# A graph attention layer: the first two groups' masks reach VectorE without the packed code

## The chip, the cores and the metric

The kernel runs on one core of a Trainium2 chip. Its engines run side by side and meet at semaphores: TensorE (PE: matrix products and transposes), VectorE (DVE), ScalarE (ACT), GpSimd (POOL) and SyncE (SP, which here only issues DMA transfers). The metric is the device time of one execution in microseconds (us); the median of three is quoted, the profile is of one more execution.

## The reference

For 8 graphs of 2048 nodes with 256 features, one layer of graph attention, a residual and a layer norm:

```
Wh = x @ W.T                          # 8 x 2048 x 256
s1, s2 = Wh @ a[:256], Wh @ a[256:]
e = leaky_relu(s1[:, :, None] + s2[:, None, :], 0.2)
e = where(adj > 0, e, -9e15)          # adj: 8 x 2048 x 2048 int32
out = layernorm(x + softmax(e, axis=-1) @ Wh)
```

## The kernel before

**Tiling.** A *tile* is 128 rows of x, 16 per graph. A *group* is 4 tiles (512 output rows, 32 groups in all). A *step* is one output tile: `s` counts 128 of them, four per group. A *quad* is a block of adjacency, 512 output rows by 512 columns, four per group: quad q of group G is loaded into slot q of `adj_q` (four slots of 1 MB).

**Tile work.** For tile n, TensorE transposes x (`x_tile`, L487, into bank `ps_x`), ScalarE takes the high half of it as fp16 (`x_high`, L617, into `xT`), VectorE the low half (`x_low`, L778). TensorE projects them (`project`, L494, six matmuls into `ps_w`). ScalarE makes two exponentials and the high half of the value (`values`, L625 to L630), VectorE its low half (`value_low`, L787). `ps_x`, `ps_w` and `xT` have two buffers each, so tile n + 2 waits for tile n.

**Mask, code, weights.** ScalarE turns a quad of int32 into bytes 0 or 1 in `mask` (L646; VectorE does so for the first two quads, L847). VectorE folds and packs a pair of quads into one code, one bit per quarter (L854, L862); TensorE transposes the code (`code_pair`, L512, into bank `ps_c`), and VectorE unpacks it into the bytes of `ps_e` (L873, L876). Then it multiplies the mask bytes by the larger of two words, in four operations of 128x512 (`weights`, L885, into `w`). One word is of the node (`words`), the other is the row of scores `s1r` of the group, the same on all partitions.

**The score rows.** Group 0's row comes by a transpose (L531) and a copy by ScalarE (L698). Each later group's row of 2 KB goes out to DRAM by a DMA that ScalarE issues (`store_row`, L637) and comes back to 128 partitions by a DMA that SyncE issues (L340), which waits for the store to land.

**Aggregation.** A step sums weights times values over 16 tiles: 16 pairs of matmuls (L502, L503) into one of two banks `acc`. ScalarE and VectorE then finish the row: `upper_half` (L660), `halves` (L815), the division and the residual `xr` (L828), the layer norm (L667, L680, and small operations of GpSimd).

**Order.** Every engine's list is written out. `first_batch` does tiles 0 to 15, with the masks, codes and weights of quads 0 to 3 between them at tile numbers that are written in the code. Then `group` runs 32 times. In step s TensorE does the transposes of tile s + 17, the projection of tile s + 16 and 16 pairs of matmuls; VectorE makes the weights of quad s + 4; ScalarE makes the mask of quad s + 7. TensorE's step s waits for `halves` of step s - 2 and for `x_low` of tile s + 16. In VectorE's step the weights stand behind the sums and `x_low`, and ahead of `value_low`. SyncE issues transfers in the order of its list, and a wait ahead of one holds all that follow: x groups 0 to 3, quads 0 to 3, x group 4, three more quads, x group 5, then the row of group 1, and so on. x group 3 first lands in a buffer of the residual, `xr[:, 1]`.

## Time and profile before

| | |
|---|---|
| median of 3 runs | 835.49 us (835.3 to 837.74) |
| the profiled execution | 836.37 us, span 834.6 us |
| TensorE busy | 806.4 us (97%) |
| VectorE busy | 758.5 us (91%) |
| ScalarE busy | 627.9 us (75%) |
| GpSimd busy | 195.6 us (23%) |
| read from memory | 176.16 MB, written 16.84 MB, 231 GB/s |

The span runs from the first to the last instruction; the 1.8 us beside it lie around the program. Busy shares are means over the span: the first 50 us, in which the first batch runs, look different from the rest, so the table by stretch and the order of time are the views to read. A duration in the order of time can overlap the next operation's start; what an operation costs in a row of others is the distance between two starts. A bracket behind a row names the idle time of that engine just before it and what ended it.

### The profile page before, as it was taken

To read this page: it belongs to the slowest core of one execution; us is meant where nothing else is said; L and a number is where in the kernel's file an instruction comes from. 1 tells how busy PE (TensorE), PEld (TensorE's weight loads), DVE (VectorE), ACT (ScalarE), POOL (GpSimd) and SP (SyncE) were. 2 spreads that over 40 slices of the span, in tenths; PEclk is the share of its full clock that TensorE was granted. 3 is DMA by queue.
4 is the path that set the end of the run, shared out by engine and by line. 5 is a ranking of instruction groups with operands and counts; after the bars stand their busy time and mean duration, and the time that the engine had idled before them with its cause. 6 is when DMAs were issued, how large, how long until landed. Compare 5 with 4: busy or idle time off the path is not lost.

```text
span 834.6 us, 16209 instructions
## 1 busy us (share of the span) xinstructions
PE 806.4 (97%) x5266; PEld 524.2 (63%) x5266; DVE 758.5 (91%) x1761; ACT 627.9 (75%) x1158; POOL 195.6 (23%) x741
## 2 busy tenths in 40 slices
PE   6579999999999999999999999999999999999996
PEld 4446666666666666666666666666666666666663
DVE  4789999999999999999999999999999999999972
ACT  4687878878788787787887887877878878777622
POOL 0002222222222222222222222222222222222222
PEclk9799999999999999999999999999999999999999
DMA  9699998888887888988888888878888777788301
GB/s 314 206 222 289 257 256 239 243 265 273 234 237 214 232 269 267 260 216 240 232 254 260 266 235 230 237 233 263 267 249 236 217 236 231 239 263 234 113 24 49
DMA packets 140005, 194.06 MB, mean 233 GB/s; under 512 B 21008, under 2 KB 70416, under 8 KB 139920
## 3 DMA queue, kind: packets, MB, share of 16 engines
q1 hardware_dynamic: 106640, 176.18, 72.3%
q10 hardware_dynamic: 33280, 16.84, 6.9%
q8 instruction: 42, 0.69, 0.4%
q14 instruction: 43, 0.35, 0.2%
HBM read 176.16 MB, written 16.84 MB: 231 GB/s over the span
## 4 chain that ended last, share of the span: by engine, by line
PE 93%; DVE 1%; ACT 0%; issue 0%; POOL 0%; POOLq 0%
PE acc L502 53%; PE acc L503 27%; PE ps_w L494 9%; PE ps_x L487 3%; PE ps_c L512 2%; DVE w L885 0%; ACT yb L680 0%; POOL rs L453 0%; DVE ps_e L876 0%; DVE st L970 0%; DVE z L815 0%; ACT upper L660 0%; POOLq L91 0%; DVE mv L972 0%; POOL ve L447 0%
## 5 line engine op out<-in xcount | busy, mean ns | idle before, releaser
L502 PE MATMUL acc<-v,w 128*128 128x512 f16 x2048 | 672.0, 379 | 0.5 <-DVE w L885 0.5
L503 PE MATMUL acc<-v,w 128*128 128x256 f16 x2048 | 558.1, 272 | 0.0
L885 DVE SCALAR_TENSOR_TENSOR w<-s1r,words,ps_e 128x512 f32<-128x512 f32 x512 | 348.3, 742 | 5.8 <-issue 0.4
L502 PEld LDWEIGHTS acc<-v,w 128*128 128x128 f16 x2048 | 200.2, 98 | 230.0 <-DVE w L885 0.7
L646 ACT ACTIVATE mask<-adj_q,consts 128x2048 uint8<-128x2048 int32 x126 | 326.3, 2590 | 5.0 <-issue 2.5
L503 PEld LDWEIGHTS acc<-v,w 128*128 128x128 f16 x2048 | 200.3, 98 | 23.7
L660 ACT ACTIVATE upper<-acc 128x256 f32<-128x256 f32 x128 | 49.0, 383 | 121.1 <-PE acc L503 121.1
L494 PE MATMUL ps_w<-wt_hl,xT 128*128 128x258 f16 x768 | 111.2, 282 | 4.6 <-DVE v L787 4.4
L434 POOL TENSOR_SCALAR ve<-ssq 128x1 f32<-128x1 f32 x127 | 24.2, 190 | 331.7 <-ACT sq L667 331.7
L876 DVE TENSOR_SCALAR ps_e<-ps_c,bits 128x256 int32<-128x256 int32 x192 | 98.7, 544 | 0.0
L815 DVE TENSOR_TENSOR z<-acc,upper 128x256 f32<-128x256 f32 x128 | 54.2, 423 | 43.4 <-ACT upper L660 40.2
L494 PEld LDWEIGHTS ps_w<-wt_hl,xT 128*128 128x128 f16 x768 | 76.8, 101 | 16.5 <-DVE xT L778 3.9
L667 ACT ACTIVATE sq<-yb,nmu 128x256 f32<-128x256 f32 x127 | 64.2, 506 | 27.5 <-ACT yb L680 16.7
L680 ACT ACTIVATE yb<-yb,nb,rs 128x256 f32<-128x256 f32 x128 | 75.1, 587 | 2.8 <-POOL nb L456 2.8
L438 POOL TENSOR_TENSOR rs<-ve,consts 128x1 f32<-128x1 f32 x127 | 69.6, 548 | 18.7
L787 DVE SCALAR_TENSOR_TENSOR v<-ps_w,dj,v 128x256 f16<-128x256 f32 x128 | 61.1, 478 | 3.6 <-ACT v L630 3.6
L828 DVE SCALAR_TENSOR_TENSOR yb<-z,rd,xr 128x255 f32<-128x255 f32 x128 | 61.5, 481 | 2.6
L427 POOL TENSOR_TENSOR tot<-sums,xr 128x1 f32<-128x1 f32 x127 | 24.1, 190 | 157.0 <-DVE yb L828 156.4
L630 ACT ACTIVATE v<-ps_w,dj 128x256 f16<-128x256 f32 x128 | 60.8, 475 | 0.0
L778 DVE SCALAR_TENSOR_TENSOR xT<-ps_x,xT 128x256 f16<-128x256 f32 x128 | 53.6, 418 | 7.9 <-ACT xT L617 7.2
L617 ACT ACTIVATE xT<-ps_x 128x256 f16<-128x256 f32 x128 | 48.7, 381 | 14.2 <-PE ps_w L494 10.9
L625 ACT ACTIVATE dj<-ps_w,consts 128x1 f32<-128x1 f32 x128 | 33.4, 261 | 27.6 <-PE ps_w L494 27.6
(72 smaller groups left out, 429.2 us busy)
## 6 DMA issues: line engine op xcount, KB each, us to landing
adj_q<-in_adj SPq DMA_DIRECT2D x128, 1024.0 KB, 11.6
xr<-in_x SPq DMA_DIRECT2D x33, 512.0 KB, 14.2
xg<-in_x SPq DMA_DIRECT2D x31, 512.0 KB, 9.2
out_y<-yb ACTq DMA_DIRECT2D x31, 512.0 KB, 13.7
s1r<-s_rows SPq DMA_DIRECT2D x31, 256.0 KB, 9.0
s_rows<-words ACTq DMA_DIRECT2D x31, 2.0 KB, 10.4
out_y<-yb ACTq DMA_DIRECT2D x1, 384.0 KB, 2.8
w_sb<-in_L_gnn_W SPq DMA_DIRECT2D x1, 256.0 KB, 2.8
```

The lines of the kernel that those rows point to most:

```text
L438: nc.gpsimd.tensor_tensor(rs[:, i:i + 1], ve[:, slot, row:row + 1], consts[:, 1:2], ALU.pow).then_inc(pool_chain, 1)
L494: mm = pe.matmul(ps_w[i][:, 0:PM], xT[:, i, xp, kb, :], wt_hl[:, wp, kb, :], start=(kb == 0 and xp + wp == 0), stop=(kb == KB - 1 and wp = ...
L502: pe.matmul(acc[c % 2][:], w_half[:, gpar, t, HIGH, rows], vt, start=(t == 0), stop=False)
L503: mm = pe.matmul(acc[c % 2][:, 0:D], w_half[:, gpar, t, LOW, rows], vt[:, 0:D], start=False, stop=(t == NT - 1))
L630: nc.scalar.activation(v[:, n // NT % 2, n % NT, HI], bank[:, NX:NX + D], ACT.Identity, scale=dj[:, i:i + 1]).then_inc(hi_ok, 1)
L646: nc.scalar.activation(bytes_of[:, slot * QC * R:(slot + 1) * QC * R].rearrange("p (j r) -> p r j", r=R), adj_q[:, slot], ACT.Sign, bias=c ...
L667: nc.scalar.activation(sq[:], yb[:, slot, row], ACT.Square, bias=nmu[:, slot, row:row + 1], accum_out=ssq[:, slot, row:row + 1]).then_inc( ...
L680: nc.scalar.activation(yb[:, slot, row], yb[:, slot, row], ACT.Identity, bias=nb[:, i:i + 1], scale=rs[:, i:i + 1]).then_inc(o_ok, 1)
L787: nc.vector.scalar_tensor_tensor(out=vt[:, LO], in0=ps_w[i][:, NX:NX + D], scalar=dj[:, i:i + 1], in1=vt[:, HI], op0=ALU.mult, op1=ALU.sub ...
L828: nc.vector.scalar_tensor_tensor(out=yb[:, self.slot, self.c, 0:D1], in0=z[:, 0:D1], scalar=rd[:, i:i + 1], in1=xr[:, self.slot, self.c, 0 ...
L876: last = nc.vector.tensor_scalar(edge_words[:, i], codeT[:, c // 2], bits[:, k:k + 1], bits[:, 0:1], ALU.logical_shift_right, ALU.bitwise_and)
L885: last = nc.vector.scalar_tensor_tensor(out=w[:, slot, c * TQ + j], in0=s1r[:, slot], scalar=words[:, (first + c) * TQ + j, 1:2], in1=edge ...
```

## The change

- Quads 0 to 7 (groups 0 and 1) get no code. TensorE transposes each quad's mask bytes as they are, four 128x128 blocks per quad (`first_edges`, into `ps_c` and `ps_e` in turn), and VectorE's weights read that bank. Quads 0 to 3 are transposed behind tiles 3, 4, 9 and 13, quads 4 to 7 at the head of steps 0 to 3. The code is made from quad 8 on; its counters are shifted by four pairs.
- VectorE's masks of quads 0 and 1 move from behind tiles 2 and 4 to ahead of tile 2's low half and behind tile 1. `first_weights` stay behind tiles 5, 8, 12 and 15.
- ScalarE's row stores of groups 1 and 2 move from behind tiles 8 and 12 to behind tiles 10 and 13, its masks of quads 5 and 6 from behind tiles 14 and 15 (before, one was between them) to behind tile 15 both.
- `xT` has three buffers instead of two.
- SyncE loads x groups and quads in turns, the residual x of group 0 with the first loads, and four instead of three quads of group 1 ahead of x group 5.

```diff
@@ -81,6 +81,8 @@
     STEPS = B * NT
     GROUPS = B * GN
     XS = 3
+    XT = 3
+    QD = 8
     assert GN == 4 and NT == 4 * TQ and GR == 512
 
     xf = x.rearrange("b n d -> (b n) d")
@@ -110,7 +112,7 @@
         xg = sb("xg", [P, XS, R, D])
         xr = sb("xr", [P, 2, R, D])
         wt_hl = sb("wt_hl", [P, 2, KB, PM], F16)
-        xT = sb("xT", [P, 2, 2, KB, P], F16)
+        xT = sb("xT", [P, XT, 2, KB, P], F16)
         yb = sb("yb", [P, 2, R, D])
         dj = sb("dj", [P, 2])
         qc = sb("qc", [P, STEPS, 2])
...
@@ -246,6 +249,7 @@
         edge_words = ps_e[:].bitcast(I32).rearrange("p (k w) -> p k w", k=2)
         edge_bytes = ps_e[:].bitcast(U8)
         HI, LO = 0, 1
+        first_bank = [ps_c, ps_e]
 
         block = ctx.enter_context(nc.Block())
 
@@ -264,7 +268,7 @@
                 self.s1_out = self.G < GROUPS - 3
 
                 self.split = self.G < GROUPS - 1
-                self.fold = c % 2 == 1 and self.s + 5 < STEPS
+                self.fold = c % 2 == 1 and self.s > 1 and self.s + 5 < STEPS
                 self.mask = self.s + 7 < STEPS
 
         def row_home(r):
@@ -320,12 +324,16 @@
                     sp.wait_ge(xT_ps, (X - (3 if X > 6 else 4)) * 4 + 4)
                 sp.dma_start(home, x_rows(X)).then_inc(signal, 16)
 
+            def load_residual(X):
+
+                sp.dma_start(xr[:, X % 2], x_rows(X)).then_inc(xr_in[X % 2], 16)
+
             for X in range(4):
                 load_x(X)
+                load_quad(0, X, 0)
+            load_residual(0)
+            load_x(4)
             for c in range(4):
-                load_quad(0, c, 0)
-            load_x(4)
-            for c in range(3):
                 load_quad(1, c, c + 1)
 
             def group(b, gp, gpar, par):
@@ -341,15 +349,15 @@
 
                 for c in range(4):
                     X, slot = (G + 2, 3) if c == 0 else (G + 3, c - 1)
-                    if X < GROUPS:
+                    if 1 < X < GROUPS:
 
                         load_quad(X, slot, G * 4 + c + 8)
-                    if c == 1 and G < GROUPS - 1:
+                    if c == 1 and 0 <= G < GROUPS - 1:
 
                         wait(sp, mean_ok, G * 4)
-                        if G < 1:
-                            sp.wait_ge(xT_ps, G * 4 + 16)
-                        sp.dma_start(xr[:, (gpar + 1) % 2], x_rows(G + 1)).then_inc(xr_in[(gpar + 1) % 2], 16)
+                        if G == 0:
+                            sp.wait_ge(xT_ps, NT)
+                        load_residual(G + 1)
 
             group(-1, 1, 1, 1)
             run(group)
@@ -487,11 +495,12 @@
                     mm = pe.transpose(ps_x[n % 2][:, kb * P:(kb + 1) * P], home[:, n % R, kb * P:(kb + 1) * P], ident[:])
                 mm.then_inc(xT_ps, 1)
 
-            def project(i):
-
+            def project(n):
+
+                i = n % 2
                 for kb in range(KB):
                     for xp, wp in PARTS:
-                        mm = pe.matmul(ps_w[i][:, 0:PM], xT[:, i, xp, kb, :], wt_hl[:, wp, kb, :],
+                        mm = pe.matmul(ps_w[i][:, 0:PM], xT[:, n % XT, xp, kb, :], wt_hl[:, wp, kb, :],
                                        start=(kb == 0 and xp + wp == 0), stop=(kb == KB - 1 and wp == 1))
                 mm.then_inc(wh_ps, 1)
 
@@ -506,12 +515,23 @@
 
             def code_pair(pair, half, unpacked):
 
-                wait(pe, code_ok, pair + 1)
-                wait(pe, edges_ok, unpacked)
+                if pair == QD // 2:
+                    pe.wait_ge(w_ok, QD - 1)
+                wait(pe, code_ok, pair - QD // 2 + 1)
+                wait(pe, edges_ok, unpacked - QD)
                 for i in range(2):
                     mm = pe.transpose(ps_c[:, (half * 2 + i) * P:(half * 2 + i + 1) * P],
                                       code[:, half, i * P:(i + 1) * P].bitcast(F32), ident[:])
                 mm.then_inc(codeT_ps, 1)
+
+            def first_edges(q):
+
+                pe.wait_ge(mask_ok, q + 1)
+                wait(pe, w_ok, q - 1)
+                for j in range(TQ):
+                    mm = pe.transpose(first_bank[q % 2][:, j * P:(j + 1) * P],
+                                      mask[:, (q % TQ * TQ + j) * P:(q % TQ * TQ + j + 1) * P], ident[:])
+                mm.then_inc(first_ps, 1)
 
             def first_batch():
 
@@ -523,16 +543,15 @@
                     if n + 2 <= NT:
                         x_tile(n + 2)
                     wait(pe, lo_ok, n - 1)
-                    project(n % 2)
+                    project(n)
+                    if n in (3, 4, 9, 13):
+                        first_edges((3, 4, 9, 13).index(n))
                     if n == 5:
 
                         pe.wait_ge(words_ok, 1)
                         for i in range(TQ):
                             mm = pe.transpose(acc[0][:, i * P:(i + 1) * P], words[:, i, 0:1].broadcast_to([P, P]), ident[:])
                         mm.then_inc(row_ps, 1)
-                        code_pair(0, 0, 0)
-                    if n == 10:
-                        code_pair(1, 1, 2)
 
             first_batch()
 
@@ -540,7 +559,9 @@
                 for c in range(4):
                     at = At(b, gp, gpar, c, par)
                     s, G, n, m = at.s, at.G, at.s + 16, at.s + 4
-                    if at.split and c % 2 == 0 and s > 0:
+                    if G == 0:
+                        first_edges(s + 4)
+                    if at.split and c % 2 == 0 and s > 2:
                         code_pair(G * 2 + 2 + c // 2, c // 2, m)
 
                     if at.xpose or at.proj:
@@ -550,11 +571,9 @@
                     if at.proj:
 
                         pe.wait_ge(lo_ok, n - 1)
-                        project(c % 2)
+                        project(n)
                     wait(pe, z_ok, s - 1)
                     for q in range(4):
-                        if s == 0 and q == 3:
-                            code_pair(2, 0, 4)
                         if c == 0:
                             pe.wait_ge(w_ok, G * 4 + q + 1)
                             pe.wait_ge(lo_ok, b * NT + q * TQ + TQ)
@@ -613,8 +632,8 @@
             def x_high(n):
 
                 act.wait_ge(xT_ps, n + 1)
-                wait(act, wh_ps, n - 1)
-                nc.scalar.activation(xT[:, n % 2, 0], ps_x[n % 2][:, 0:KB * P].rearrange("p (k o) -> p k o", k=KB),
+                wait(act, wh_ps, n - XT + 1)
+                nc.scalar.activation(xT[:, n % XT, 0], ps_x[n % 2][:, 0:KB * P].rearrange("p (k o) -> p k o", k=KB),
                                      ACT.Copy, scale=XW_SCALE).then_inc(xT_hi_ok, 1)
 
             def values(n):
@@ -641,7 +660,10 @@
 
                 slot = q % TQ
                 act.wait_ge(adj_in[slot], (q // TQ + 1) * 16)
-                wait(act, code_ok, (q - TQ) // 2 + 1)
+                if q < QD + TQ:
+                    wait(act, first_ps, q - TQ + 1)
+                else:
+                    act.wait_ge(code_ok, (q - TQ - QD) // 2 + 1)
                 act.wait_ge(mask_ok, q)
                 nc.scalar.activation(
                     bytes_of[:, slot * QC * R:(slot + 1) * QC * R].rearrange("p (j r) -> p r j", r=R),
@@ -696,10 +718,12 @@
 
                         act.wait_ge(row_ps, 1)
                         nc.scalar.activation(s1r[:, 0], acc[0][:], ACT.Copy).then_inc(s1_in[0], 16)
-                    if n in (8, 12):
-                        store_row(n // 4 - 1)
-                    if n in (5, 8, 12, 14, 15):
-                        mask_quad((5, 8, 12, 14, 15).index(n) + 2)
+                    if n in (10, 13):
+                        store_row((10, 13).index(n) + 1)
+                    if n in (5, 8, 12):
+                        mask_quad((5, 8, 12).index(n) + 2)
+                mask_quad(5)
+                mask_quad(6)
 
             first_batch()
 
...
@@ -857,15 +881,15 @@
 
             def pack(pair, half):
 
-                wait(dve, folded, pair + 1)
-                wait(dve, codeT_ps, pair - 1)
+                wait(dve, folded, pair + 1 - QD // 2)
+                wait(dve, codeT_ps, pair - 1 - QD // 2)
                 nc.vector.scalar_tensor_tensor(out=code[:, half], in0=quarters[:, half, 2],
                                                scalar=bits[:, 2:3], in1=quarters[:, half, 0],
                                                op0=ALU.logical_shift_left, op1=ALU.bitwise_or).then_inc(code_ok, 1)
 
             def unpack(c, pair, m):
 
-                wait(dve, codeT_ps, pair + 1)
+                wait(dve, codeT_ps, pair + 1 - QD // 2)
                 wait(dve, w_ok, m)
                 for i in range(2):
                     k = c % 2 * 2 + i
@@ -879,41 +903,36 @@
 
             def weights(c, m, slot, first):
 
-                wait(dve, edges_ok, m + 1)
+                if m < QD:
+                    wait(dve, first_ps, m + 1)
+                else:
+                    wait(dve, edges_ok, m - QD + 1)
+                edges = first_bank[m % 2][:].bitcast(U8) if m < QD else edge_bytes
                 wait(dve, words_ok, first + c + 1)
                 for j in range(TQ):
                     last = nc.vector.scalar_tensor_tensor(out=w[:, slot, c * TQ + j], in0=s1r[:, slot],
                                                           scalar=words[:, (first + c) * TQ + j, 1:2],
-                                                          in1=edge_bytes[:, j * GR:(j + 1) * GR],
+                                                          in1=edges[:, j * GR:(j + 1) * GR],
                                                           op0=ALU.max, op1=ALU.mult)
                 last.then_inc(w_ok, 1)
 
-            def first_quad(q):
-
-                unpack(q, q // 2, q)
+            def first_weights(q):
+
                 dve.wait_ge(s1_in[0], 16)
                 weights(q, q, 0, 0)
 
             def first_batch():
 
+                first_mask(0)
                 for n in range(NT):
+                    quad = (5, 8, 12, 15).index(n) if n in (5, 8, 12, 15) else None
                     if n + 2 <= NT:
                         x_low(n + 2)
                     value_low(n)
-                    if n == 2:
-                        first_mask(0)
-                    if n == 4:
+                    if quad is not None:
+                        first_weights(quad)
+                    if n == 1:
                         first_mask(1)
-                        fold(0, 0)
-                        pack(0, 0)
-                    if n == 9:
-                        fold(1, 1)
-                        pack(1, 1)
-                    if n == 15:
-                        fold(2, 0)
-                        pack(2, 0)
-                    if n in (5, 8, 12, 15):
-                        first_quad((5, 8, 12, 15).index(n))
 
             first_batch()
 
@@ -948,7 +967,7 @@
                         pack(pair, pair % 2)
                     if rows.on:
                         rows.residual()
-                    if at.split:
+                    if at.split and m >= QD:
                         unpack(c, at.G * 2 + 2 + c // 2, m)
                     if s > 2:
                         check(s - 3)
```

On TensorE, from tile 7's transposes to tile 8's, before. `L487` is an x transpose, `L494` a projection, `L531` the transposes of group 0's words, `L512` a code pair:

```order
L487 MATMUL ps_x<-ident,xg 128x128 [waits xT_ok]
L487 MATMUL ps_x<-ident,xg 128x128
L494 MATMUL ps_w<-wt_hl,xT 128x258 [waits lo_ok]
L494 MATMUL ps_w<-wt_hl,xT 128x258 x5
L531 MATMUL acc<-ident,words 128x128 [waits words_ok]
L531 MATMUL acc<-ident,words 128x128 x3
L512 MATMUL ps_c<-ident,code 128x128 [waits code_ok]
L512 MATMUL ps_c<-ident,code 128x128
L487 MATMUL ps_x<-ident,xg 128x128 [waits x_in2,xT_ok]
L487 MATMUL ps_x<-ident,xg 128x128
```

and now; `L495`, `L503` and `L553` are the first three of these, `L532` is `first_edges`:

```order
L532 MATMUL ps_e<-ident,mask 128x128 [waits mask_ok]
L532 MATMUL ps_e<-ident,mask 128x128 x3
L495 MATMUL ps_x<-ident,xg 128x128 [waits xT_ok]
L495 MATMUL ps_x<-ident,xg 128x128
L503 MATMUL ps_w<-wt_hl,xT 128x258 [waits lo_ok]
L503 MATMUL ps_w<-wt_hl,xT 128x258 x5
L553 MATMUL acc<-ident,words 128x128 [waits words_ok]
L553 MATMUL acc<-ident,words 128x128 x3
L495 MATMUL ps_x<-ident,xg 128x128 [waits x_in2,xT_ok]
L495 MATMUL ps_x<-ident,xg 128x128
```

The code pair, which waited for VectorE's packed code, no longer stands between the words and tile 8; the mask of quad 1 is transposed ahead of tile 7, and by its place it waits for that mask alone.

On SyncE, from the first x groups to the row of group 1 (`L340`), before. `L321` loads an x group, `L314` a quad:

```order
L321 DMA xg<-in_x 128x4x256 x3
L321 DMA xr<-in_x 128x4x256
L314 DMA adj_q<-in_adj 128x4x512 x4
L321 DMA xg<-in_x 128x4x256 [waits xT_ps]
L314 DMA adj_q<-in_adj 128x4x512 [waits mask_ok] x3
L321 DMA xg<-in_x 128x4x256 [waits xT_ps]
L340 DMA s1r<-s_rows 128x512 [waits s1_out1]
L314 DMA adj_q<-in_adj 128x4x512 [waits mask_ok] x2
```

and now, from quad 2 on; `L325`, `L318`, `L329` (the residual) and `L348` (the row):

```order
L318 DMA adj_q<-in_adj 128x4x512
L325 DMA xr<-in_x 128x4x256
L318 DMA adj_q<-in_adj 128x4x512
L329 DMA xr<-in_x 128x4x256
L325 DMA xg<-in_x 128x4x256 [waits xT_ps]
L318 DMA adj_q<-in_adj 128x4x512 [waits mask_ok] x4
L325 DMA xg<-in_x 128x4x256 [waits xT_ps]
L348 DMA s1r<-s_rows 128x512 [waits s1_out1]
L318 DMA adj_q<-in_adj 128x4x512 [waits mask_ok] x3
```

The residual x of group 0 and one more quad stand ahead of the row's load and its wait; three quads stand behind it, and the next x group follows them.

## Rows read from the trace of the kernel before

**Rows 1.** Table by stretch: busy time and instructions per engine, TensorE clock, DMA share, GB/s.
```profile
30.00:40.00 10.00, 3.86 (x23) 2.98 (x22) 6.46 (x13) 5.11 (x13) 0.00 (x0) 0.66 0.26 77
...
60.00:800.00 740.00, 739.97 (x4879) 480.14 (x4877) 703.47 (x1620) 579.93 (x1045) 184.54 (x696) 1.00 0.83 241
```

**Rows 2.** TensorE in order of time: start, duration, line, operands; idle before, its releaser.
```profile
22.11 0.44 PE L512 MATMUL ps_c<-ident,code 128*128 128x128 f32 x2 [2.04 <-DVE code L862]
...
22.61 1.48 PE L494 MATMUL ps_w<-wt_hl,xT 128*128 128x258 f16 x6
23.88 0.63 PE L487 MATMUL ps_x<-ident,xg 128*128 128x128 f32 x2
...
36.78 0.69 PE L512 MATMUL ps_c<-ident,code 128*128 128x128 f32 x2 [6.14 <-DVE code L862]
...
46.57 1.45 PE L494 MATMUL ps_w<-wt_hl,xT 128*128 128x258 f16 x6 [3.64 <-DVE v L787]
...
49.53 0.58 PE L502 MATMUL acc<-v,w 128*128 128x512 f16 x1
...
54.52 0.39 PE L502 MATMUL acc<-v,w 128*128 128x512 f16 x1 [0.51 <-DVE w L885]
...
55.83 0.38 PE L487 MATMUL ps_x<-ident,xg 128*128 128x128 f32 x2
56.05 0.82 PE L494 MATMUL ps_w<-wt_hl,xT 128*128 128x258 f16 x6
56.71 0.38 PE L502 MATMUL acc<-v,w 128*128 128x512 f16 x1
```

**Rows 3.** ScalarE in order of time, same columns; ACTq is its DMA issue.
```profile
16.48 0.38 ACT L617 ACTIVATE xT<-ps_x 128x256 f16<-128x256 f32 x1 [0.23 <-PE ps_w L494]
...
17.75 0.38 ACT L617 ACTIVATE xT<-ps_x 128x256 f16<-128x256 f32 x1 [0.23 <-PE ps_w L494]
...
21.15 2.59 ACT L646 ACTIVATE mask<-adj_q,consts 128x2048 uint8<-128x2048 int32 x1
...
28.75 2.72 ACTq L637 DMA_DIRECT2D s_rows<-words  x1
31.58 2.56 ACT L646 ACTIVATE mask<-adj_q,consts 128x2048 uint8<-128x2048 int32 x1 [2.35 <-issue]
34.01 0.35 ACT L617 ACTIVATE xT<-ps_x 128x256 f16<-128x256 f32 x1
...
34.92 0.39 ACT L617 ACTIVATE xT<-ps_x 128x256 f16<-128x256 f32 x1
...
66.05 2.60 ACT L646 ACTIVATE mask<-adj_q,consts 128x2048 uint8<-128x2048 int32 x1 [1.84 <-DMA adj_q<-in_adj]
```

**Rows 4.** VectorE in order of time, from 55.74 us.
```profile
55.74 2.72 DVE L885 SCALAR_TENSOR_TENSOR w<-s1r,words,ps_e 128x512 f32<-128x512 f32 x4
58.38 0.47 DVE L787 SCALAR_TENSOR_TENSOR v<-ps_w,dj,v 128x256 f16<-128x256 f32 x1
```

**Rows 5.** SyncE's DMA issues in order of time.
```profile
39.09 0.35 SPq L340 DMA_DIRECT2D s1r<-s_rows  x1
```

**Rows 6.** DMA issues, 28.5 to 29 us: count, KB, us to landing.
```profile
s_rows<-words ACTq DMA_DIRECT2D x1, 2.0 KB, 10.3
```

**Rows 7.** All DMA from 39 to 50 us.
```profile
DMA packets 1467, 1.85 MB, mean 168 GB/s; under 512 B 561, under 2 KB 570, under 8 KB 1467
...
s1r<-s_rows SPq DMA_DIRECT2D x1, 256.0 KB, 5.8
s_rows<-words ACTq DMA_DIRECT2D x1, 2.0 KB, 12.7
```

**Rows 8.** DMA issues from 56 to 59 us.
```profile
s1r<-s_rows SPq DMA_DIRECT2D x1, 256.0 KB, 16.6
s_rows<-words ACTq DMA_DIRECT2D x1, 2.0 KB, 14.4
```

**Rows 9.** DMA issues of the whole span, median us to landing.
```profile
s1r<-s_rows SPq DMA_DIRECT2D x31, 256.0 KB, 9.0
```

5 lines of the change are left out of this document (3 added, 2 removed).

## The prediction

> **What bounds the kernel now.** I read the table of stretches first. Between 60 and 800 us TensorE is busy 739.97 of 740 us [rows 1]: nothing that only frees another engine there can move the end, and only an instruction added to or taken from TensorE counts. What is left is the start. From 30 to 40 us TensorE is busy 3.86 of 10 us and its granted clock averages 0.66 [rows 1]. The order of time on TensorE then says where the start ends: the first aggregation matmul runs at 49.53 us [rows 2], and behind it there is one wait worth naming, 0.51 us at 54.52 for the weights of quad 3. So the time is the moment of that first matmul plus an almost rigid tail. (A quad is one block of 512 x 512 adjacency; quads 0 to 3 feed steps 0 to 3, quads 4 to 7 steps 4 to 7; a step is 128 rows of one output.)
>
> Ahead of 49.53 us three waits of TensorE stand out [rows 2]: 2.04 and 6.14 us for a packed code (the operation on `code`), and 3.64 us for a value of tile 13 that VectorE could write only when ScalarE was through a mask. The 6.14 us has a further cause in ScalarE's order: issuing the first row store takes 2.72 us, the mask of quad 3 starts 2.35 us late behind it, and that mask is what the code waits for [rows 3].
>
> **What goes.** Codes of quads 0 to 7 (fold, pack, unpack) are not made. TensorE's two code waits, 2.04 + 6.14, go with them: the new transposes wait only for a mask, and the mask that each takes was made at least four tiles earlier (quads 2, 3), or earlier on VectorE (quads 0, 1). The wait of 3.64 us goes because the masks of quads 5 and 6 move behind tile 15. The third buffer for transposed x lets ScalarE run one tile ahead; I cost it at nothing, since pitches below are measured with two. Waits of one engine are not simply subtracted, as the next engine's limit takes their place; so I add up the new start along the engine that is late next.
>
> **The new start.** That is ScalarE, in whose order three masks still stand between tiles (after 5, 8 and 12). It begins mask 2 at 21.15 us [rows 3]; I keep that, as VectorE's first two masks now come earlier while TensorE gains two groups of four transposes ahead of it. From there:
> - masks 2, 3, 4: 3 x 2.43 (31.58 to 34.01 [rows 3]) = 7.3
> - tiles 6 to 13, the last one that the first aggregation waits for through the pair of banks: tiles that queued up during a mask go at 0.91 (34.01 to 34.92), the others at 1.27 (16.48 to 17.75) [rows 3]: 5 x 0.91 + 3 x 1.27 = 8.4
> - two row stores, now after tiles 10 and 13: 2.35 for the first, as in the trace, and about 0.4 for the second = 2.7
> - VectorE's half of tile 13's value, 0.5 (the operation of 0.47 in [rows 4])
> - TensorE: two projections, two x transposes (0.22 and 0.66 per tile, from the starts 55.83, 56.05 and 56.71 [rows 2]) and four mask transposes at 0.11: 0.66 + 0.44 + 0.22 + 0.66 = 2.0
>
> Sum 42.0 us, 7.5 earlier than 49.53. Bounds: 39.7 if the first store issues like later ones; with TensorE at half clock in its last part (a projection then takes 1.27 instead of 0.66, starts 22.61 and 23.88 [rows 2]) 44; and if every tile goes at half clock, 1.7 a tile with its two transposes, 8 x 1.7 = 13.6 in place of 8.4 and 4.0 in place of 2.0 put the start at 49, no gain. I take 42.0.
>
> **What is added to the dense part.** Steps 0 to 3 get four groups of four transposes, and lose two pairs of code transposes: 12 more at 0.11 (half of 0.22) = 1.3 us. The 0.51 us for quad 3 goes: its weights (2.72 [rows 4]) start right behind tile 15 and are ready before the fourth quarter of step 0. Net gain so far 7.5 - 1.3 + 0.5 = 6.7 us.
>
> The Trainium skill, "TensorE: Matmul & The Clock Gate", Part 4 (PE-mode transpose), gives about 275 ns for one transpose inside a kernel. By that the 12 would cost 3.3 us and the net would be 4.7. The rows here have two in 0.22 us back to back, so the sum keeps 1.3.
>
> **What is late next: the second score row.** Group 1's weights need the row of scores of x group 1. ScalarE stores it to DRAM, SyncE waits for the store and loads it back broadcast. Before, the load was issued at 39.09 [rows 5] and took 5.8 us [rows 7], so the row was there at about 45 us, against a use at 55.74 [rows 4]: 10 us of cover. The change eats that cover from both ends: the use moves 7.5 us earlier, and the store moves from tile 8 to tile 10. Its issue comes at 21.15 + 2.43 + (2 x 0.91 + 1.27) + 2.43 + 2 x 0.91 = 30.9 us. Store to landing was 10.3 us with the queues running empty [rows 6], 12.7 with adjacency loads beside it [rows 7], 14.4 at most [rows 8]. Now loads are beside it (quads 5 to 7 and an x group), so I take 12.7: 43.6 us. Load to landing was 5.8 us alone [rows 7], 16.6 beside loads [rows 8], 9.0 in the median of 31 [rows 9]. Few loads are open then, the second store's writes are: 9.0. The row is there at 52.6 us.
>
> VectorE's order makes that felt. The weights of quad 4 are queued ahead of step 0's sums and of tile 18's low half: 2.72 [rows 4] and three short operations, each priced as the first of them, 0.47 [rows 4], 4.1 in all, so tile 18 is ready at 56.7. TensorE wants it for step 2. Step 0's aggregation starts at 42.0 and takes 5.4 (from 49.53 to 55.83, less the wait of 0.51 and a code pair of about 0.4 [rows 2]); step 1 takes 0.44 + 0.88 + 5.4 = 6.7; with four mask transposes, 0.44, TensorE comes to tile 19's transposes, which wait for tile 18, at 54.6. Stall 2.1 us. The same order delays the transposes of quad 6, which now wait for the weights of quad 4; they lie inside that stall. After it VectorE has a lighter step than before (no unpack) and catches up by step 4.
>
> Below it lies a second cover. ScalarE's masks of quads 8 to 10 wait for loads which SyncE issues behind the row load. In the trace mask 9 already waited 1.84 us for its quad [rows 3], and from 39 to 50 us, with a row store and a row load among them, the queues moved only 168 GB/s [rows 7]. Quad 7 and the first residual x are now ahead of the row load, 1.5 MB less behind it. I cost this at nothing; if that cover is gone, TensorE loses another 1 to 3 us at steps 3 and 4.
>
> **The sum.** 6.7 - 2.1 = 4.6 us. The profiled execution took 836.37 us (span 834.6, 1.8 around it), 0.9 above the median of 835.49. 836.37 - 4.6 = 831.8 for an execution like that; against the median **830.9 us**.
>
> **Rivals.**
> - *The row is in time.* If store and load take 10.3 and 5.8 us, it lands at 47.0, earlier than the 50.5 from which it decides, and nothing stalls: 6.7 us, 828.8; with a first store that issues in 0.4 us, 9 us, 826.5. For it: these are the trace's own first store and load. Against: they ran with the queues idle. A page makes this case too: the Trainium skill, "DMA: Bandwidth & Descriptors", section "Anatomy of one DMA", puts a transfer at 2.0 us plus its bytes over 436 GB/s, which would have the row at some 36 us. The trace does not agree, with 10.3 us for a store of 2 KB.
> - *The start does not come earlier than about 47 us.* TensorE at half clock (0.66 of full in the worst stretch, [rows 1]) paces the tiles at 1.7: gain about 1.5, 834. For it: with fewer long waits the work is still thin; against: the two longest waits, next to which the slow rows stand, are those that go.
> - *Slower: the row is late.* With the longest pair of the trace, 14.4 and 16.6 [rows 8], it lands at 61.9; tile 18 is ready at 66.0, TensorE stalls 11.4 us at step 2, and then runs its first work at half clock as it did after 3.64 us idle (1.45 for six matmuls at 46.57 [rows 2]), some 1.7 us more: 13.1 against 6.7, that is 842. It takes back the whole gain from a landing at 57, and is slower by more than 0.3% from 59.7. For it: that pair ran beside just such loads. Against: fewer loads are open at 44 us here.
>
> **How the numbers follow.** Forecast (830 to 833) 0.42; row in time 0.30; start not earlier 0.16; row late 0.12. A measurement can tell about 0.3%, 2.5 us. Faster than 833.0: 0.40 + 0.30 + 0.02 = 0.72. Slower than 838.0: 0.10, from the late row and a little of the thin start; same 0.18. The range takes in the case without any stall at its low end and half of the late row's at its high end: 826.3 to 836.5; the forecast's own range is 830 to 833.
>
> **What would show it.** Right: no code wait on TensorE before the first aggregation matmul, and that matmul at 40 to 44 us; a wait of VectorE's weight operation for the row load at step 0, and one of TensorE at step 2, of 1 to 5 us; from 100 us on the same dense TensorE. Wrong: the first aggregation after 46 us; no wait at step 2, or one above 6 us; waits of masks for loads that reach TensorE; waits of TensorE past step 8.

## The result: 7.7 us faster, with the start earlier than forecast and part of it given back

The changed kernel takes 827.88 us (median of 4 runs, 826.52 to 828.43) against 835.61 us for the kernel before in the same comparison: a ratio of 0.9901, interval 0.9883 to 0.9919. The forecast was 830.9. The sign was right and the time lies inside the stated range of 826.3 to 836.5, but 3 us below the forecast and below the 830 to 833 that the forecast itself allowed. It lies inside the rival "the row is in time" (826.5 to 828.8). The profiled execution took 827.56 us, its span 825.7; the span before was 834.6, so 8.9 us went.

The table by stretch of the changed kernel answers to [rows 1], with the same columns (TensorE, weight loads, VectorE, ScalarE, GpSimd, granted clock, DMA share, GB/s):

```profile
30.00:40.00 10.00, 7.52 (x63) 5.86 (x61) 8.31 (x18) 9.40 (x22) 0.98 (x5) 1.00 0.92 234
60.00:800.00 740.00, 738.20 (x4861) 478.00 (x4859) 698.87 (x1609) 577.24 (x1044) 184.24 (x696) 1.00 0.82 240
```

From 30 to 40 us TensorE is busy 7.52 us instead of 3.86, at a granted clock of 1.00 instead of 0.66. From 60 to 800 us it now misses 1.8 us of the 740; before it missed 0.03. That second row is where a part of the gain went. TensorE in order of time (start, duration, line, operands, idle before and releaser) shows both ends; it answers to [rows 2]:

```profile
36.37 0.82 PE L503 MATMUL ps_w<-wt_hl,xT 128*128 128x258 f16 x6 [2.25 <-DVE v L811]
37.03 0.60 PE L532 MATMUL ps_c<-ident,mask 128*128 128x128 f32 x4
...
38.35 0.38 PE L511 MATMUL acc<-v,w 128*128 128x512 f16 x1
...
43.55 0.60 PE L532 MATMUL ps_e<-ident,mask 128*128 128x128 f32 x4
43.98 0.38 PE L495 MATMUL ps_x<-ident,xg 128*128 128x128 f32 x2
...
50.06 0.60 PE L532 MATMUL ps_c<-ident,mask 128*128 128x128 f32 x4
50.80 0.44 PE L495 MATMUL ps_x<-ident,xg 128*128 128x128 f32 x2
...
70.16 0.44 PE L495 MATMUL ps_x<-ident,xg 128*128 128x128 f32 x2 [0.24 <-DVE xT L802]
...
78.01 0.41 PE L523 MATMUL ps_c<-ident,code 128*128 128x128 f32 x2 [1.55 <-DVE ps_e L900]
```

The first aggregation matmul runs at 38.35 us, 11.2 earlier than 49.53. No wait for a code stands ahead of it any more, but one of 2.25 us for a value does, at 36.37. Behind it four mask transposes take 0.43 (43.55 to 43.98). At 50.06 they are followed after 0.74 instead, 0.3 of idle at step 2. Then come 0.24 at step 5 and 1.55 at step 6. So the account of the span is 11.2 for the start, plus 0.5 for quad 3's wait that is gone, less 0.9 for eight more transposes (8 x 0.11) and 2.1 for the three new waits: 8.7. Eight and not twelve, because the group of quad 4 runs at 37.03, ahead of the first aggregation matmul, and is part of the start. That leaves 0.2 of the 8.9 unexplained, and I do not assign it.

ScalarE in order of time answers to [rows 3]:

```profile
20.09 2.58 ACT L668 ACTIVATE mask<-adj_q,consts 128x2048 uint8<-128x2048 int32 x1
...
29.63 0.42 ACTq L656 DMA_DIRECT2D s_rows<-words  x1
...
32.22 2.59 ACT L668 ACTIVATE mask<-adj_q,consts 128x2048 uint8<-128x2048 int32 x1
...
50.83 2.60 ACT L668 ACTIVATE mask<-adj_q,consts 128x2048 uint8<-128x2048 int32 x1 [2.58 <-DMA adj_q<-in_adj]
...
58.18 2.59 ACT L668 ACTIVATE mask<-adj_q,consts 128x2048 uint8<-128x2048 int32 x1 [3.11 <-DMA adj_q<-in_adj]
...
65.53 2.58 ACT L668 ACTIVATE mask<-adj_q,consts 128x2048 uint8<-128x2048 int32 x1 [2.62 <-DMA adj_q<-in_adj]
```

The issue of the first row store takes 0.42 us where it took 2.72. The masks of quads 8, 9 and 10 now wait for their loads, 8.3 us in sum; before, these three waited 2.5 us, 1.84 of it for quad 9. VectorE, SyncE and the DMA view show how this travels. VectorE in order of time (answering to [rows 4]):

```profile
46.97 2.72 DVE L913 SCALAR_TENSOR_TENSOR w<-s1r,words,ps_c 128x512 f32<-128x512 f32 x4 [3.10 <-DMA s1r<-s_rows]
...
60.80 0.75 DVE L878 SCALAR_TENSOR_TENSOR mask<-mask,bits 128x512 int32<-128x512 int32 x1 [2.04 <-ACT mask L668]
...
69.35 0.43 DVE L839 TENSOR_TENSOR z<-acc,upper 128x256 f32<-128x256 f32 x1 [2.69 <-ACT upper L682]
```

SyncE's DMA issues in order of time (answering to [rows 5]):

```profile
28.88 0.63 SPq L325 DMA_DIRECT2D xg<-in_x  x1
42.41 0.35 SPq L348 DMA_DIRECT2D s1r<-s_rows  x1
42.80 4.28 SPq L318 DMA_DIRECT2D adj_q<-in_adj  x3
```

And the DMA view from 42.3 to 42.6 us (KB, us from issue to landing; answering to [rows 7]):

```profile
s1r<-s_rows SPq DMA_DIRECT2D x1, 256.0 KB, 4.5
```

SyncE issues the row load at 42.41, the moment at which the store of 29.63 has landed (12.8 us), and has issued nothing since 28.88. The row lands 4.5 us later, at 46.9, and VectorE has waited 3.10 us for it. Behind it stand the loads of quads 8 to 10, so their masks are late, VectorE's fold (60.80) and sum (69.35) wait for ScalarE, and 1.55 us of it reach TensorE at 78.01.

### The profile page after: what moved, and what is told of

The parts are those of the page before. It is cut to its first block, busy times and chain, and to the rows that moved or that the text cites. A ratio compares the mean times of both kernels' runs of the same rounds, so it can differ in the third digit from the quotient of the medians.

```text
span 825.7 us, 16224 instructions
## 1 busy us (share of the span) xinstructions
PE 805.3 (98%) x5290; PEld 524.9 (64%) x5290; DVE 746.0 (90%) x1737; ACT 626.9 (76%) x1158; POOL 194.7 (24%) x741
## 4 chain that ended last, share of the span: by engine, by line
PE 90%; DVE 1%; issue 0%; ACT 0%; POOL 0%; POOLq 0%; DVEq 0%
PE acc L511 51%; PE acc L512 26%; PE ps_w L503 8%; PE ps_x L495 3%; PE ps_c L523 2%; DVE w L913 0%; DVE ps_e L900 0%; DVE z L839 0%; DVE mask L878 0%; ACT yb L702 0%; POOL rs L461 0%; DVE st L989 0%; DVE ps_e L897 0%; DVE v L811 0%; ACT upper L682 0%
## 5 line engine op out<-in xcount | busy, mean ns | idle before, releaser
L512 PE MATMUL acc<-v,w 128*128 128x256 f16 x2048 | 558.1, 273 | 0.0
L913 DVE SCALAR_TENSOR_TENSOR w<-s1r,words,ps_e 128x512 f32<-128x512 f32 x496 | 337.4, 742 | 4.8
L512 PEld LDWEIGHTS acc<-v,w 128*128 128x128 f16 x2048 | 200.1, 98 | 23.6
L503 PE MATMUL ps_w<-wt_hl,xT 128*128 128x258 f16 x768 | 108.3, 278 | 2.8 <-DVE v L811 2.8
L900 DVE TENSOR_SCALAR ps_e<-ps_c,bits 128x256 int32<-128x256 int32 x180 | 92.6, 545 | 0.0
L503 PEld LDWEIGHTS ps_w<-wt_hl,xT 128*128 128x128 f16 x768 | 75.5, 99 | 13.5 <-DVE xT L802 2.5
L495 PE MATMUL ps_x<-ident,xg 128*128 128x128 f32 x248 | 48.9, 281 | 4.8 <-DVE xT L802 2.5
```

Source lines behind the costliest of these rows:

```text
L495: mm = pe.transpose(ps_x[n % 2][:, kb * P:(kb + 1) * P], home[:, n % R, kb * P:(kb + 1) * P], ident[:])
L503: mm = pe.matmul(ps_w[i][:, 0:PM], xT[:, n % XT, xp, kb, :], wt_hl[:, wp, kb, :], start=(kb == 0 and xp + wp == 0), stop=(kb == KB - 1 and ...
L512: mm = pe.matmul(acc[c % 2][:, 0:D], w_half[:, gpar, t, LOW, rows], vt[:, 0:D], start=False, stop=(t == NT - 1))
L900: last = nc.vector.tensor_scalar(edge_words[:, i], codeT[:, c // 2], bits[:, k:k + 1], bits[:, 0:1], ALU.logical_shift_right, ALU.bitwise_and)
L913: last = nc.vector.scalar_tensor_tensor(out=w[:, slot, c * TQ + j], in0=s1r[:, slot], scalar=words[:, (first + c) * TQ + j, 1:2], in1=edge ...
```

## The experiments

Every kernel below is an edit of the changed kernel. Times are medians; each ratio is to the kernel before, with its interval. "Start" is the time of the first aggregation matmul in the profiled execution (38.35 in the changed kernel, 49.53 before). Row references [rows n] are to the kernel before.

**1. Everything but the codes.** The order moves stay; quads 0 to 7 are packed, turned and unpacked as codes again.

```diff
-                    if n in (3, 4, 9, 13):
-                        first_edges((3, 4, 9, 13).index(n))
+                        code_pair(0, 0, 0)
+                    if n == 10:
+                        code_pair(1, 1, 2)
...
-                    if G == 0:
-                        first_edges(s + 4)
+                        if s == 0 and q == 3:
+                            code_pair(2, 0, 4)
```

> The changed kernel with the packed codes of the first two groups put back; loads in turns, early masks, late row stores, masks behind tile 15 and the third xT buffer stay. Theory A (the codes are what held the start): VectorE gets fold, pack and unpack of quads 0 to 5 back, about 7.7 us of work ahead of the first aggregation, and TensorE its waits for code; that matmul comes at 44 us or later instead of 38.35, time 832 or more. Theory B (the new order of loads, masks and stores is what brought the start forward): at 41 us or earlier, time 830 or less.

Measured: 834.37, ratio 0.9986 (0.9974 to 0.9999), start 46.23. TensorE in order of time:

```profile
34.04 0.69 PE L518 MATMUL ps_c<-ident,code 128*128 128x128 f32 x2 [3.62 <-DVE code L870]
...
43.61 1.11 PE L500 MATMUL ps_w<-wt_hl,xT 128*128 128x258 f16 x6 [3.65 <-DVE v L795]
...
53.09 0.39 PE L508 MATMUL acc<-v,w 128*128 128x512 f16 x1 [1.99 <-DVE w L893]
```

The order moves alone bring the start 3.3 us forward. Then TensorE waits 1.99 us, where it waited 0.51 before, for the weights of a quad that still comes through a code. Without the mask transposes nearly nothing of the gain is there.

**2. The mask transposes alone.** Loads, places of masks and stores, and two xT buffers as in the kernel before.

```diff
-    XT = 3
+    XT = 2
...
-                load_quad(0, X, 0)
-            load_residual(0)
-            load_x(4)
...
+                load_quad(0, c, 0)
+            load_x(4)
+            for c in range(3):
...
+                    if n in (8, 12):
+                        store_row((8, 12).index(n) + 1)
+                    if n in (5, 8, 12, 14, 15):
+                        mask_quad((5, 8, 12, 14, 15).index(n) + 2)
...
+                    if n == 2:
+                        first_mask(0)
+                    if n == 4:
+                        first_mask(1)
```

> The kernel before with the codes of the first two groups replaced by transposes of the mask bytes, and nothing else moved. Theory A: the first aggregation comes at 42 us or earlier, but quad 7 is loaded behind the row again, so ScalarE waits for it; time 829 to 832. Theory B: the first aggregation at 46 us or later, time 833 or more.

Measured: 836.34, ratio 1.0028 (1.0005 to 1.0051), start 47.55. My theory that this part alone carries the gain fell; the rival with a start of 46 or more fits. TensorE in order of time:

```profile
17.23 0.66 PE L532 MATMUL ps_c<-ident,mask 128*128 128x128 f32 x4 [1.39 <-DVE mask L869]
...
21.70 0.66 PE L532 MATMUL ps_e<-ident,mask 128*128 128x128 f32 x4 [2.93 <-DVE mask L869]
...
44.00 1.45 PE L503 MATMUL ps_w<-wt_hl,xT 128*128 128x258 f16 x6 [2.24 <-DVE v L809]
```

The waits for a code became waits for VectorE's masks (1.39 and 2.93), because these are still written behind tiles 2 and 4. So 2.0 us of start from this part, 3.3 from the other, and 11.2 from both: the parts need each other. Some of the 11.2 is TensorE's clock: from 36.80 to 39.40 us the changed kernel runs at a granted clock of 1.00, while it is 0.54 here from 44.10 to 47.50, 0.58 in experiment 1 from 43.60 to 46.20, and 0.50 in the kernel before from 46.60 to 49.50, so near the lower of its two levels, 1.2 GHz. All four stretches stand behind a wait for a value, of 2.2 to 3.7 us.

**3. The old load order and the old places of VectorE's masks.**

```diff
-                first_mask(0)
                 for n in range(NT):
...
+                    if n == 2:
+                        first_mask(0)
+                    if n == 4:
+                        first_mask(1)
```

and SyncE's order of loads as in experiment 2.

> The changed kernel with the old order of loads (x groups first, three quads of group 1 ahead of the row, residual behind it) and VectorE's masks at their old places. If the loads matter behind the start (my reading: quad 7 and the residual would land after the row, and the mask of quad 7 is due at about 44 us): the first aggregation within 2 us of 38.35, waits of ScalarE for quads 7 to 9 of 5 us or more in a piece, TensorE waits of 2 to 4 us more at steps 1 to 6, time 830 to 833. If only the start counts and loads are covered: 828 to 829.

Measured: 838.97, ratio 1.0034 (1.0023 to 1.0045), start 44.56. The start is 6.2 us later than in the changed kernel, where I had expected it within 2 us, and the time is above the 830 to 833 that I had written. TensorE has the same two mask waits as in experiment 2 (1.39 and 2.60); some 1.6 of the 6.2 us is its clock, 0.54 from 41.60 to 44.50. Then quad 7, issued behind the row load again, is late. ScalarE, then TensorE:

```profile
56.98 2.56 ACT L668 ACTIVATE mask<-adj_q,consts 128x2048 uint8<-128x2048 int32 x1 [7.64 <-DMA adj_q<-in_adj]
...
60.60 0.44 PE L495 MATMUL ps_x<-ident,xg 128*128 128x128 f32 x2 [3.73 <-DVE xT L802]
```

With loads and VectorE's masks left where they were, the rest of the change makes the kernel 0.3% slower than before. Moving them is a condition of the gain; how it divides between the loads and the masks was not tested.

**4. Masks 5 and 6 back behind tiles 14 and 15.**

```diff
-                    if n in (5, 8, 12):
-                        mask_quad((5, 8, 12).index(n) + 2)
-                mask_quad(5)
-                mask_quad(6)
+                    if n in (5, 8, 12, 14, 15):
+                        mask_quad((5, 8, 12, 14, 15).index(n) + 2)
```

> The changed kernel with the masks of quads 5 and 6 back behind tiles 14 and 15. If ScalarE's order sets the start (theory of the prediction): mask 5 (2.45 us) stands ahead of tile 15 whose projection the first aggregation follows, the start moves by 2 to 2.5 us and the time to about 830. If ScalarE has slack there: 828 or less, and quads 9 and 10 are asked for earlier, which might take 1 us off the waits for them.

Measured: 826.54, ratio 0.989 (0.9872 to 0.9908), start 40.33. The start is 2.0 us later, but not because of the moved mask: mask 5 begins at 37.06, behind the value for which TensorE waits, and no wait of TensorE follows. TensorE, from that wait to the start:

```profile
36.78 1.45 PE L503 MATMUL ps_w<-wt_hl,xT 128*128 128x258 f16 x6 [2.26 <-DVE v L809]
...
40.33 0.38 PE L511 MATMUL acc<-v,w 128*128 128x512 f16 x1
```

The wait ends 0.4 us later than in the changed kernel (36.37), and the same work behind it takes 3.55 us instead of 1.98: the granted clock is 0.50 from 36.80 to 39.40 us, the 1.2 GHz level, where the changed kernel has 1.00, after the same idle time (2.26 and 2.25). Why the clock fell in one and not in the other is open. So ScalarE had slack here, as the second of the two expectations has it, and this run does not show that the place of masks 5 and 6 sets the start. The time is no longer for the later start. Behind the start TensorE has no wait, and ScalarE's masks of quads 8 to 10 wait 4.1 us in place of 8.3:

```profile
51.50 2.61 ACT L668 ACTIVATE mask<-adj_q,consts 128x2048 uint8<-128x2048 int32 x1 [2.20 <-DMA adj_q<-in_adj]
...
57.70 2.61 ACT L668 ACTIVATE mask<-adj_q,consts 128x2048 uint8<-128x2048 int32 x1 [1.94 <-DMA adj_q<-in_adj]
```

From the start to the end the span is 784.8 us here and 787.4 in the changed kernel. So the last 2 us of start that the changed kernel gains are given back at these loads. The interval overlaps that of the changed kernel, so this is the lowest median, not a proven improvement.

**5 and 6. Quad 8's load, and then those of quads 8 and 9, ahead of the row load.** The natural cure for late masks.

```diff
                 if G + 6 < GROUPS:
                     load_x(G + 6)
+                if G < 0:
+                    load_quad(2, 0, 5)
```

> The changed kernel with quad 8's load moved ahead of the load of group 1's row in SyncE's list. Theory (what is left after the start is that SyncE stands at the row's wait from 29.5 to 42.4 us while the queues run empty from 36 us, and quads 8 to 10 then come late): quad 8 lands near 39 instead of 50.8, the masks' waits of 2.58 and 3.11 us shrink, TensorE's wait of 1.55 us at 78 goes at least in part; time 826 to 827.5. Rival (the quads' own transfer limits, not the wait ahead of them): same waits, 828. Second rival: quad 8 delays the row and TensorE stalls at step 2: 829 or more.

> As the one with quad 8 moved, and quad 9 as well ahead of the row. Quad 9's slot is free when mask 5 is made, at about 40.5 us, so SyncE still reaches the row before its store lands at 42.4. Theory: masks 8 and 9 wait for no load, TensorE waits for nothing after the first aggregation but the few tenths at step 2; time 825.5 to 827. Rival: quad 9's transfer runs beside the row's load, which then takes 9 us or more instead of 4.5; VectorE's wait for the row grows from 3.1 to 7 us or more and TensorE stalls 3 us or more at step 2: 828.5 or more.

Measured: 834.58, ratio 0.9987 (0.9978 to 0.9996), and 837.63, ratio 1.0026 (1.0017 to 1.0035). The starts are 40.23 and 40.11; what is lost is lost behind them. Of the first of the two, in this order: SyncE's issues, VectorE, TensorE:

```profile
35.17 0.54 SPq L318 DMA_DIRECT2D adj_q<-in_adj  x1
42.52 0.35 SPq L350 DMA_DIRECT2D s1r<-s_rows  x1
...
55.17 2.72 DVE L915 SCALAR_TENSOR_TENSOR w<-s1r,words,ps_c 128x512 f32<-128x512 f32 x4 [10.32 <-DMA s1r<-s_rows]
...
58.04 1.09 PE L534 MATMUL ps_c<-ident,mask 128*128 128x128 f32 x4 [5.93 <-DVE w L915]
```

and the DMA view for 35.1 to 35.9 us of that kernel, with the quad and the second row store (KB, us to landing):

```profile
adj_q<-in_adj SPq DMA_DIRECT2D x1, 1024.0 KB, 19.2
s_rows<-words ACTq DMA_DIRECT2D x1, 2.0 KB, 19.1
```

The row load is issued at the old moment, so the first store is not late. But quad 8 takes 19.2 us, with the row stores open beside it, the row lands right behind it (12.6 us instead of 4.5), and TensorE waits 5.93. With two quads ahead VectorE waits 13.69 and TensorE 8.52. This is what the prediction's third rival describes, a late row; the order of the loads decides whether it comes.

**7. Row stores back behind tiles 8 and 12.**

```diff
-                    if n in (10, 13):
-                        store_row((10, 13).index(n) + 1)
+                    if n in (8, 12):
+                        store_row((8, 12).index(n) + 1)
```

> The changed kernel with the row stores back behind tiles 8 and 12. Theory (a store takes some 12.8 us wherever it is, and all that SyncE has behind it moves with it): issue about 3.5 us earlier, at 26, the row's load at 39, quads 8 to 10 some 3 us earlier, VectorE's wait for the row gone; the 1.8 us of TensorE's waits behind the start go; if the issue takes 0.4 us, time 826 to 827; if it takes 2.7 us at that place as in the kernel before, mask 3 and the start come 2.3 us later and the time is 827.5 to 829.

Measured: 829.73, ratio 0.9931 (0.9917 to 0.9944), start 43.13. ScalarE, then TensorE:

```profile
25.44 3.42 ACTq L656 DMA_DIRECT2D s_rows<-words  x1
28.96 2.56 ACT L668 ACTIVATE mask<-adj_q,consts 128x2048 uint8<-128x2048 int32 x1 [3.04 <-issue]
...
32.26 0.69 PE L495 MATMUL ps_x<-ident,xr 128*128 128x128 f32 x2 [4.90 <-DVE xT L802]
```

The long issue is back, 3.42 us, with the wait of the mask behind it, and the start is 4.8 us later, not the 2.3 that I had written for a long issue: behind its wait of 4.90 us TensorE runs at a granted clock of 0.53 from 32.30 to 36.50, near the 1.2 GHz level. The time is only 1.9 us longer, still above the 827.5 to 829 expected. Behind the start TensorE has no wait, and the span from there to the end is 784.8 us, as in experiment 4.

**8. Row stores later, behind tiles 12 and 14.**

```diff
-                    if n in (10, 13):
-                        store_row((10, 13).index(n) + 1)
+                    if n in (12, 14):
+                        store_row((12, 14).index(n) + 1)
```

> The changed kernel with the row stores behind tiles 12 and 14. Theory (the row was just in time: TensorE needs it at 46.9 by the prediction's working with the measured start, it landed at 46.94): store issued at about 32, landed at 45, row there at 49.5; TensorE stalls 2.5 to 3 us at step 2 and the quads come 3 us later too, waits at steps 5 and 6 of 3 us or more; time 830.5 to 833. Rival (the row had slack of 3 us or more): 828.

Measured: 828.70, ratio 0.9922 (0.9908 to 0.9935), start 38.58. The 830.5 to 833 that I expected of it missed: the store is issued 2.3 us later (31.91), but lands in 12.2 us and the row load in 3.6, so the row is there at 47.7 and not at 49.5, and VectorE waits 3.63 in place of 3.10. TensorE pays in full for what is left of the delay. In order of time:

```profile
50.60 0.63 PE L532 MATMUL ps_c<-ident,mask 128*128 128x128 f32 x4
...
51.57 0.44 PE L495 MATMUL ps_x<-ident,xg 128*128 128x128 f32 x2 [0.34 <-DVE xT L802]
```

Step 1 takes 6.83 us (43.77 to 50.60) instead of 6.51 (43.55 to 50.06 in the changed kernel), and from 50.60 to 51.57 it takes 0.97 where four transposes take 0.43: 0.9 us lost at step 2 instead of 0.3. The row came 0.8 later and the start 0.2, so the row had no slack; it was the load that was short.

**9. Two xT buffers instead of three.**

```diff
-    XT = 3
+    XT = 2
```

> The changed kernel with two xT buffers instead of three, so that each tile's conversion waits for the projection one tile earlier again. Theory A (the third buffer is not what brings the start): TensorE's first aggregation matmul within 1 us of the 38.35 of the changed kernel, time 827 to 829. Rival B (the third buffer is needed to run the fillers of the first batch beside the mask transposes): start 40.5 or later, with a TensorE wait for xT behind one of the mask groups, time 829 to 832.

Measured: 828.76, ratio 0.9912 (0.9891 to 0.9934), start 39.66. The start is 1.3 us later, between what the two theories wrote, the time within what the runs can tell apart, and no wait for xT shows behind a group of mask transposes. ScalarE waits for a projection again, 0.56 us at 25.72 and at 31.64, which it does not do there in the changed kernel. So the third buffer, which the prediction costed at nothing, is worth up to 1.3 us of start in this pair of profiles; in the time no difference can be told.

**10. Each mask transpose of steps 0 to 3 issued twice.**

```diff
-                for j in range(TQ):
+                for j in [j for j in range(TQ) for _ in range(2 if q > 3 else 1)]:
```

> The changed kernel with each mask transpose of steps 0 to 3 issued twice, 16 transposes more on TensorE where it waits for nearly nothing. Theory A (a transpose back to back costs 0.11 us, as four of them 0.44 apart in the trace show): 1.8 us more, less up to 1 us that falls into the 1.6 us at 78.0 where TensorE waits in the changed kernel: 828.5 to 830. Rival B (each costs the 0.275 us of the Trainium skill's page on TensorE's matmul and clock gate, PE-mode transpose): 4.4 us more, 831 to 833.

Measured: 827.37, ratio 0.9902 (0.9878 to 0.9925). A group of eight lasts 1.04 us where one of four lasts 0.60:

```profile
44.27 1.04 PE L532 MATMUL ps_e<-ident,mask 128*128 128x128 f32 x8
```

Four more cost 0.44, so one costs 0.11 us. The Trainium skill, "TensorE: Matmul & The Clock Gate", Part 4, has about 275 ns for one inside a kernel. The trace agrees with that as the length of one: the transposes of x and of codes between 60 and 800 us last 273 ns each in the mean. In a row they overlap, so 0.11 is the price of one more, and rival B took a length for a price. But the time did not rise by the 1.8 us that sixteen of them cost, nor reach the 828.5 to 830 that I had written. The interval alone, some 2 us each way, would not settle that; the profile does better: its span is 825.2 against 825.7, and TensorE has no wait behind the start (39.07, with the four extra transposes of quad 4 ahead of it), while the masks of quads 8 to 10 still wait 2.52, 2.46 and 2.28 for their loads. The extra work took the place of the waits. So up to about 80 us the loads pace the changed kernel, and some 2 us of TensorE's work or start are free there.

**11. As 5, with the second row store moved behind mask 6.** It asks whether the second store was what held quad 8.

```diff
-                    if n in (10, 13):
-                        store_row((10, 13).index(n) + 1)
+                    if n == 10:
+                        store_row(1)
...
                 mask_quad(6)
+                store_row(2)
```

> Quad 8's load ahead of the score row's load, and the second row store moved behind masks 5 and 6 after tile 15, so that only the first 4-byte store is in flight beside quad 8. Theory A (it was the second store, issued behind quad 8's 512 KB, that crawled with it and held the row to 55): quad 8 lands at 44 or earlier, the row by 49, ScalarE's wait for quad 8 falls from 2.6 us to under 1, time 826 to 828.5. Rival B (one such store beside a load is enough): quad 8 at 50 or later, row at 50 or later, time 832 or more.

Measured: 835.42, ratio 0.9995 (0.9982 to 1.0008), start 40.66. ScalarE's issue of that store, SyncE's of the quad and of the row load, then VectorE and TensorE:

```profile
41.93 0.38 ACTq L658 DMA_DIRECT2D s_rows<-words  x1
...
35.52 0.54 SPq L318 DMA_DIRECT2D adj_q<-in_adj  x1
42.65 0.35 SPq L350 DMA_DIRECT2D s1r<-s_rows  x1
...
54.74 2.72 DVE L916 SCALAR_TENSOR_TENSOR w<-s1r,words,ps_c 128x512 f32<-128x512 f32 x4 [9.56 <-DMA s1r<-s_rows]
...
57.60 1.08 PE L534 MATMUL ps_c<-ident,mask 128*128 128x128 f32 x4 [5.06 <-DVE w L916]
```

The theory that only the second store does it fell in its numbers: quad 8 (1024 KB, not the 512 of the expectation) landed at 53.3, 17.8 us after its issue, the row at 54.7, as the rival had it. The second store was issued at 41.93, earlier than I had meant, so that from there both were open. But the queues were slow ahead of it: 82 GB/s from 36 to 38 us, 99 from 38 to 40 and 133 from 40 to 42, with the first store and the last parts of quad 7 and of x group 5 open beside quad 8. So the second store is not needed for a slow load. That the first one is the cause is not shown, as no run leaves it out; quads 5 and 6 landed at 31.4 and 34.1, 2.7 us apart, and the first store was issued at 30.31. Which of the two holds the row is not shown either.

**12. Experiments 4 and 8 together.**

```diff
+                    if n in (12, 14):
+                        store_row((12, 14).index(n) + 1)
+                    if n in (5, 8, 12, 14, 15):
+                        mask_quad((5, 8, 12, 14, 15).index(n) + 2)
```

> Masks 5 and 6 back behind tiles 14 and 15, and the row stores behind tiles 12 and 14. Theory A (the loads of quads 8 to 10 bind the time between 50 and 80 us whichever way the start moves by 2 us): start 39 to 41, time 826 to 828, equal to masks 5 and 6 moved alone (826.5). Rival B (the start counts by itself, and both edits add up or cancel as single terms): earlier store issue means less or more of the start, 829 or later, or below 825.5.

Measured: 829.04, ratio 0.9918 (0.9897 to 0.994), start 40.91. The theory's 826 to 828 missed by a microsecond. The store is issued at 32.57, the row load takes 6.4 us (43.97 to 50.4), VectorE waits 6.16 and TensorE twice, 0.50 and 0.34. The start is at the lower clock again (0.53 from 37.30 to 40.90). Experiment 8 had a shorter row load, 3.6 us, and that is not a property of the order. No version ran faster than the changed kernel by more than the runs can tell; that of experiment 4 has the lowest median.

## Why the prediction was right or wrong

**The start came earlier than the sum, along the path that the sum took.** It was to come at 42.0 and came at 38.35, ahead of the 40 to 44 that would show the prediction right. TensorE waits for no code ahead of it, and the stretch from 30 to 40 us is denser, at a granted clock of 1.00. Two items of the sum were mis-sized. The first store was entered at 2.35 "as in the trace" and its issue took 0.42, which is 1.9 of the 3.65; the prediction had this as its lower bound (39.7, where its own 0.4 for a short issue gives 40.1) and chose the wrong end. Mask 2 was kept at 21.15 and began at 20.09, another 1.1; with two xT buffers it begins at 20.73 (experiment 9). The rest, 0.7, is spread over the tiles. TensorE's last part was entered at 2.0 and took 1.98, at full clock; in experiments 4, 5, 11 and 12 it ran at 0.50 to 0.54 and took 3.5 to 3.6, so that this term came out is luck in part. With the store's issue at 3.42 the start is at 43.13 (experiment 7).

**One wait that was to go stayed.** The prediction says that the 3.64 us for tile 13's value go because masks 5 and 6 move. 2.25 us of it are still there, at 36.37. ScalarE before shows why:

```profile
41.54 2.56 ACT L646 ACTIVATE mask<-adj_q,consts 128x2048 uint8<-128x2048 int32 x1
...
44.52 0.48 ACT L630 ACTIVATE v<-ps_w,dj 128x256 f16<-128x256 f32 x1
...
45.83 2.58 ACT L646 ACTIVATE mask<-adj_q,consts 128x2048 uint8<-128x2048 int32 x1
```

Mask 5 begins at 45.83, when ScalarE was through with tile 13's value (44.52). Mask 4 (41.54) is ahead of that value, and so it is in the changed kernel. The sum took no harm, since it ran along ScalarE with mask 4 in it.

**The step that failed is the row of scores.** Forecast: store issued at 30.9, 12.7 us to land, row load 9.0, row there at 52.6, a stall of 2.1 us at step 2. Measured: 29.63, 12.8, 4.5, and 46.9, with 0.3 at step 2. The store's duration was right to 0.1. The load was entered at the median of the whole span, 9.0 [rows 9], where the row taken under like conditions, few loads open, was 5.8 [rows 7], and the text had said that few loads are open then. The wait of VectorE for the row did come (3.10), as forecast, but TensorE got to tile 18 with only 0.3 left of it. So the rival "the row is in time" nearly happened at TensorE, with its variant of the short store issue, 826.5, but by other terms: 12.8 and 4.5 us and not 10.3 and 5.8. TensorE came to tile 18 at about 50.5, and tile 18 was ready 3.9 us behind the row (50.80 and 46.94), so the row had to be there at 46.6 to cost nothing: a near meeting of two times that each were forecast 4 to 6 us later. A wait at step 2 of 0.3 us is also short of the 1 to 5 that the prediction named as its sign of being right. The Trainium skill, "DMA: Bandwidth & Descriptors", section "Anatomy of one DMA", gives 2.0 us plus bytes over the rate for transfers that GpSimd issues. The two here are issued by ScalarE and SyncE, and the rows have 12.8 us for a store of 2 KB and 4.5 for the load.

**The second cover was gone, and was costed at nothing.** The prediction named it (masks 8 to 10 behind the row load), priced it at 1 to 3 us at steps 3 and 4, and listed waits of masks for loads that reach TensorE as a sign of being wrong. They came. They cost 1.8 us (0.24 and 1.55), at steps 5 and 6, through VectorE's fold. Two runs bear this out as a limit: a start 2.0 us later cost nothing that can be measured (experiment 4), nor did sixteen more transposes (experiment 10), and TensorE had no wait left behind the start in either. Had it been entered, the sum would have come out at 2.8 instead of 4.6, further from the result; it came as near as it did because this error stands against the others.

**The small terms.** A transpose costs 0.11 (0.43 for four, and 0.44 for four more in experiment 10), and quad 3's wait is gone, as forecast. But the sum counts the group of quad 4 twice: its 0.44 is in the start, as the four mask transposes of the last part, and again among the twelve of the dense part. Behind the start eight are added, 0.9 us and not 1.3.

**The errors together.** Start 3.65 too late, stall 1.8 too long and one group counted twice, 0.4: 5.9 in the kernel's favour; second cover 1.8 against it; 0.2 unexplained in its favour. That makes the 4.3 between the 4.6 forecast and the 8.9 measured in the profiled executions.

**The rivals.** "Not earlier than about 47" is refuted for the whole change, but each of its parts alone comes near that number (46.23 and 47.55). "The row is late" did not come, yet experiments 5, 6 and 11 produced it by moving loads ahead of the row: a row at 55.1, 58.2 and 54.7, and the gain gone.
